# Attention of 16 heads: one shared list of steps, or a written order for each engine

### What is the reference?

```python
q = jnp.einsum('bim,ghmd->bghid', x, w_aq)
k = jnp.einsum('bim,gmd->bgid', x, w_ak)
v = jnp.einsum('bim,gmd->bgid', x, w_av)
q = _rope(q)
k = _rope(k)
s = jnp.einsum('bghid,bgjd->bghij', q * qk_mult, k * qk_mult)
s = s - INF_APPROX * mask          # mask = (i < j)
p = jax.nn.softmax(s, axis=-1)
o = jnp.einsum('bghij,bgjd->bghid', p, v)
r = jnp.einsum('bghid,ghdm->bim', o, w_ao)
...
x = x + 0.5 * _L0_ffn_ref(_layernorm(x), ...)
x = x + _L0_attn_ref(_layernorm(x), ...)
x = x + 0.5 * _L0_ffn_ref(_layernorm(x), ...)
```

### Which lines change?

`head_plan` and its helpers are gone. In their place stand four tables of text, one for each of TensorE (PE), VectorE (DVE), ScalarE (ACT) and GpSimd (POOL), each with the steps of `body`, `next`, `edge` and `last` in the order in which that engine takes them; `steps_of` turns the text into steps ("+" marks work for the next head). What a step does on an engine, its semaphores, the banks and the buffers are unchanged, and no step is added or left out. The three transpose banks are now handed out in TensorE's order. The opening of the attention keeps its shared list.

```diff
@@ -723,21 +723,9 @@
 ITEMS = CHUNKS
 ADDS = 2 * BLOCKS
 SLOTS = 3
-FLUSH = 1
-LAG = 2
 ROWS = NB * BLOCKS
 
 
-def cut(sizes, first=0):
-
-    return [range(first + sum(sizes[:q]), first + sum(sizes[:q + 1])) for q in range(len(sizes))]
-
-
-
-
-BESIDE = (1, 1, 2, 4)
-BESIDE_EDGE = (2, 1, 1, 1, 2, 1, 1, 1, 2, 1, 1, 2)
-GROUPS = [cut((1, 1, 1, 1)), cut((2, 2, 2, 2)), cut((3, 3, 3, 3)), cut((3, 3, 2, 0), sum(BESIDE))]
 STATS = 8
 
 
@@ -759,134 +747,71 @@
     return NB * i * (i + 1) // 2 + j
 
 
-def head_plan():
...
-    return body, {kind: tail(kind) for kind in ("next", "edge", "last")}
+PE_ORDER = {
+    "body": """S4.0 S4.1 T0.0 T0.1 S5.0 T0.2 S5.1 V0.0 T0.3 S6.0 S6.1 S7.0 S7.1 V0.1 S8.0 V0.2 S8.1 V0.3 S8.2 T1.0
+             T1.1 T1.2 S9.0 S9.1 S9.2 V1.0 T1.3 S10.0 R0.0 S10.1 S10.2 R0.1 V1.1 S11.0 T1.4 V1.2 S11.1 T1.5 V1.3
+             S11.2 V1.4 T1.6 S12.0 T1.7 V1.5 S12.1 S12.2 V1.6 V1.7 S12.3 T2.0 T2.1 T2.2 S13.0 V2.0 S13.1 T2.3
+             S13.2 S13.3 V2.1 V2.2 T2.4 T2.5 R1.0 S14.0 S14.1 S14.2 S14.3 V2.3 R1.1 T2.6 V2.4 T2.7 V2.5 T2.8
+             S15.0 V2.6 S15.1 S15.2 T2.9 S15.3 V2.7 T2.10 V2.8 T2.11 V2.9""",
+    "next": """V2.10 T3.0 T3.1 V2.11 XQ0+ XQ1+ R2.0 R2.1 V3.0 T3.2 T3.3 XQ2+ V3.1 T3.4 V3.2 T3.5 XQ3+ V3.3 T3.6
+             V3.4 T3.7 V3.5 T3.8 S0.0+ V3.6 T3.9 V3.7 T3.10 V3.8 T3.11 V3.9 T3.12 V3.10 T3.13 V3.11 T3.14 V3.12
+             T3.15 V3.13 V3.14 V3.15 S1.0+ S2.0+ S3.0+ R3.0 R3.1""",
+    "edge": """T3.0 V2.10 T3.1 V2.11 XK0+ XK1+ V3.0 T3.2 XK2+ XK3+ R2.0 XQ0+ R2.1 XQ1+ T3.3 V3.1 V3.2 T3.4 T3.5
+             V3.3 T3.6 XQ2+ V3.4 T3.7 V3.5 V3.6 XQ3+ V3.7 T3.8 T3.9 U0+ T3.10 V3.8 T3.11 U1+ V3.9 T3.12 V3.10
+             T3.13 V3.11 U2+ V3.12 T3.14 T3.15 U3+ V3.13 V3.14 V3.15 XV0+ XV1+ XV2+ XV3+ R3.0 S0.0+ S1.0+ S2.0+
+             S3.0+ R3.1""",
+    "last": """T3.0 V2.10 V2.11 T3.1 T3.2 V3.0 T3.3 V3.1 V3.2 T3.4 T3.5 V3.3 R2.0 R2.1 T3.6 V3.4 T3.7 V3.5 T3.8
+             V3.6 T3.9 V3.7 T3.10 V3.8 T3.11 V3.9 T3.12 V3.10 T3.13 V3.11 T3.14 V3.12 T3.15 V3.13 V3.14 V3.15
+             R3.0 R3.1""",
+}
+DVE_ORDER = {
+    "body": """S4.0 S4.1 T0.0 S5.0 S5.1 T0.1 S6.0 S6.1 S7.0 T0.2 S7.1 T0.3 S8.0 WO S8.1 S8.2 T1.0 O0 S9.0 S9.1 S9.2
+             T1.1 T1.2 S10.0 N1 T1.3 S10.1 R0.0 S10.2 R0.1 S11.0 S11.1 T1.4 S11.2 T1.5 T1.6 T1.7 S12.0 S12.1
+             S12.2 S12.3 T2.0 O1 S13.0 T2.1 T2.2 S13.1 S13.2 S13.3 T2.3 T2.4 WQ+ S14.0 S14.1 S14.2 T2.5 S14.3
+             R1.0 R1.1 T2.6 T2.7 S15.0 N2 T2.8 S15.1 S15.2 S15.3 T2.9 T2.10 T2.11""",
+    "next": """O2 T3.0 T3.1 R2.0 XQ0+ XQ1+ N3 R2.1 T3.2 T3.3 T3.4 YQ0+ YQ1+ T3.5 XQ2+ XQ3+ T3.6 T3.7 T3.8 YQ2+
+             S0.0+ T3.9 T3.10 T3.11 T3.12 T3.13 T3.14 T3.15 YQ3+ S1.0+ O3 S2.0+ S3.0+ R3.0 R3.1 N0+""",
+    "edge": """WK+ T3.0 O2 N3 XK0+ XK1+ T3.1 R2.0 YK0+ T3.2 WV+ XK2+ R2.1 YK1+ T3.3 YK2+ XK3+ T3.4 T3.5 XQ0+ T3.6
+             YK3+ T3.7 XQ1+ YQ0+ T3.8 T3.9 XQ2+ T3.10 T3.11 YQ1+ T3.12 T3.13 XQ3+ YQ2+ T3.14 T3.15 YQ3+ O3 XV0+
+             XV1+ XV2+ XV3+ S0.0+ S1.0+ S2.0+ S3.0+ R3.0 R3.1 N0+""",
+    "last": """T3.0 O2 T3.1 T3.2 T3.3 T3.4 T3.5 R2.0 R2.1 N3 T3.6 T3.7 T3.8 T3.9 T3.10 T3.11 T3.12 T3.13 T3.14
+             T3.15 O3 R3.0 R3.1""",
+}
+ACT_ORDER = {
+    "body": """T0.0 E4.0 T0.1 T0.2 E4.1 E5.0 E5.1 E6.0 E6.1 T0.3 E7.0 E7.1 O0 T1.0 E8.0 E8.1 T1.1 T1.2 E8.2 E9.0
+             T1.3 E9.1 E9.2 E10.0 E10.1 E10.2 T1.4 T1.5 E11.0 E11.1 T1.6 T1.7 E11.2 O1 T2.0 E12.0 E12.1 T2.1
+             E12.2 T2.2 E12.3 T2.3 E13.0 T2.4 E13.1 E13.2 E13.3 T2.5 T2.6 E14.0 T2.7 E14.1 E14.2 E14.3 T2.8 T2.9
+             T2.10 E15.0 T2.11 E15.1""",
+    "next": """T3.0 O2 E15.2 XQ0+ T3.1 E15.3 XQ1+ T3.2 T3.3 YQ0+ T3.4 T3.5 YQ1+ XQ2+ XQ3+ T3.6 T3.7 T3.8 YQ2+ T3.9
+             T3.10 T3.11 T3.12 E0.0+ T3.13 YQ3+ T3.14 T3.15 O3 E1.0+ E2.0+ E3.0+""",
+    "edge": """T3.0 T3.1 E15.2 O2 E15.3 XK0+ T3.2 XK1+ YK0+ XK2+ YK1+ XK3+ T3.3 YK2+ T3.4 XQ0+ T3.5 YK3+ T3.6 T3.7
+             XQ1+ YQ0+ XQ2+ T3.8 T3.9 T3.10 YQ1+ T3.11 YQ2+ U0+ XQ3+ T3.12 T3.13 U1+ YQ3+ T3.14 U2+ T3.15 U3+ O3
+             XV0+ XV1+ XV2+ XV3+ E0.0+ E1.0+ E2.0+ E3.0+""",
+    "last": """T3.0 O2 T3.1 T3.2 T3.3 E15.2 E15.3 T3.4 T3.5 T3.6 T3.7 T3.8 T3.9 T3.10 T3.11 T3.12 T3.13 T3.14 T3.15
+             O3""",
+}
+POOL_ORDER = {
+    "body": """""",
+    "next": """XQ0+ XQ1+ XQ2+ XQ3+""",
+    "edge": """XK0+ XK1+ XK2+ XK3+ XQ0+ XQ1+ XQ2+ XQ3+""",
+    "last": """""",
+}
+
+
+def steps_of(text):
+
     plan = []
...
+    for word in text.split():
+        nxt = int(word.endswith("+"))
+        word = word.rstrip("+")
+        if word[0] == "W":
+            plan.append(("W" + word[1], (), nxt) if word[1] in "OQ" else ("WKV", (word[1],), nxt))
+        elif word[0] in "XY" and word[1] != "V":
+            plan.append((word[0], (word[1], int(word[2:])), nxt))
         else:
...
+            what = "XV" if word[0] == "X" else word[0]
+            plan.append((what, tuple(int(n) for n in word[len(what):].split(".")), nxt))
+    return plan
 
 
 def opening_plan():
@@ -925,8 +850,7 @@
     def sem(name):
         return top.enter_context(nc.semaphore(f"at_{name}"))
 
-    body, tails = head_plan()
-    uses = {kind: bank_uses(body + tail) for kind, tail in tails.items()}
+    uses = {kind: bank_uses(steps_of(PE_ORDER["body"] + " " + PE_ORDER[kind])) for kind in ("next", "edge", "last")}
 
     last = [("T", (BLOCKS - 1, ROWS - 1)), ("R", (BLOCKS - 1, 0)), ("R", (BLOCKS - 1, 1))]
     assert all(len(u) % SLOTS == 0 and u[-SLOTS:] == last for u in uses.values())
@@ -984,8 +908,9 @@
 
         XG = BLOCKS * (1 + H)
 
-        def walk(eng, steps):
-
+        def walk(eng, order, steps):
+
+            body, tails = steps_of(order["body"]), {kind: steps_of(order[kind]) for kind in ("next", "edge", "last")}
             steps(opening_plan(), "next", 0, 0, 0)
             with eng.Fori(0, G - 1) as g:
                 with eng.Fori(0, H - 1) as h:
@@ -1079,7 +1004,7 @@
                         pool.wait_ge(x_cos, n + 1)
                         pool.tensor_tensor(turned[:, r, :], turned[:, r, :], swapped[:, r, :], ALU.add).then_inc(x_turned, 1)
 
-            walk(pool, steps)
+            walk(pool, POOL_ORDER, steps)
 
         @block.scalar
         def _(act):
@@ -1138,7 +1063,7 @@
                         act.wait_ge(pv_done, hh * ITEMS + item_no(which[0], NB * (which[0] + 1) - 1) + 1)
                         nc.scalar.activation(ot[:, 0, :], o_bank[:, :], ACT.Copy).then_inc(o_hi, 1)
 
-            walk(act, steps)
+            walk(act, ACT_ORDER, steps)
 
         @block.tensor
         def _(pe):
@@ -1263,7 +1188,7 @@
                                                 wo[:, wi, :], start=m == 0, stop=m == 2)
                         ins.then_inc(r_banked, 1)
 
-            walk(pe, steps)
+            walk(pe, PE_ORDER, steps)
 
         @block.vector
         def _(dve):
@@ -1385,7 +1310,7 @@
                                                            x[:, tt + t, :], ALU.mult, ALU.add)
                         ins.then_inc(r_added, 1)
 
-            walk(dve, steps)
+            walk(dve, DVE_ORDER, steps)
 
 
 def program(nc, x_in, w_aq, w_ak, w_av, w_ao, w_cls, bias, w_gate_up, w_down, cos, sin, out):
```

More of the change, by code:

```diff
@@ L759, in item_no @@
     return NB * i * (i + 1) // 2 + j
-def head_plan():
-    plan = []
[L766 to L875, removed]
-        else:
[L877 to L887, removed]
-    return body, {kind: tail(kind) for kind in ("next", "edge", "last")}
```

### Where does the old version spend its time?

One profiled execution on the slowest core, in us unless ns is written; L12 is line 12 of the kernel. 1 busy time (PEld: TensorE's weight loads), 2 busy tenths in 40 slices (PEclk: granted clock), 3 DMA queues, 4 the chain that ended last, 5 costly groups with the idle time before them and its releaser, 6 DMA issues. The chain is left out here.

```text
span 1749.3 us, 28497 instructions
## 1 busy us (share of the span) xinstructions
PE 1537.6 (88%) x9034; PEld 1258.3 (72%) x9034; DVE 1266.5 (72%) x2760; ACT 986.9 (56%) x2436; POOL 384.8 (22%) x323
## 2 busy tenths in 40 slices
PE   7781699999999999999999999999999999988870
PEld 4660478788877787878777878787788888776650
DVE  6524777878787878778778778787878787866524
ACT  2120466666666666666666666667666666652220
POOL 1684312020205020202040202102211202000783
PEclk9796799999999999999999999999999999997795
DMA  9787100000000000000000000000000000008788
GB/s 317 201 197 183 63 7 1 6 0 6 0 7 7 8 1 6 0 6 7 7 2 7 3 3 3 3 7 7 4 4 4 3 3 0 1 2 284 201 192 221
DMA packets 85759, 86.87 MB, mean 50 GB/s; under 512 B 8481, under 2 KB 83361, under 8 KB 85409
## 3 DMA queue, kind: packets, MB, share of 16 engines
q1 hardware_dynamic: 73376, 67.87, 12.2%
q0 software_dynamic: 12288, 17.83, 5.5%
HBM read 56.82 MB, written 28.87 MB: 49 GB/s over the span
## 5 line engine op out<-in xcount | busy, mean ns | idle before, releaser
L1248 PE MATMUL at_o<-at_pt,at_vv 128*128 128x512 f32 (+3 forms) x1920 | 516.1, 387 | 23.1 <-DVE at_pt L1370 20.7
L1135 ACT ACTIVATE at_pt<-at_t 128x512 fp32r<-128x512 f32 (+3 forms) x640 | 334.3, 533 | 328.6 <-PE at_t L1235 326.9
L1370 DVE TENSOR_TENSOR at_pt<-at_t,at_pt 128x512 fp32r<-128x512 f32 (+3 forms) x640 | 381.6, 607 | 121.7 <-ACT at_pt L1135 118.1
L1221 PE MATMUL at_s<-at_kt,at_qt 128*128 128x512 f32 (+3 forms) x1920 | 446.1, 368 | 23.1 <-ACT at_prob L1128 17.8
L1128 ACT ACTIVATE at_prob<-at_s,at_neg_max 128x512 f32<-128x512 f32 (+3 forms) x640 | 393.3, 629 | 46.6 <-DVE at_neg_max L1352 24.3
L1221 PEld LDWEIGHTS at_s<-at_kt,at_qt 128*128 128x128 f32 x1920 | 331.8, 189 | 99.8 <-ACT at_prob L1128 43.7
L1347 DVE TENSOR_REDUCE at_row_max<-at_s 128x1 f32<-128x512 f32 (+2 forms) x576 | 337.6, 619 | 34.7 <-PE at_s L1221 23.9
L1077 POOL TENSOR_TENSOR at_swapped<-at_swapped,at_sin 128x512 f32<-128x512 f32 x80 | 106.3, 1329 | 1103.8 <-ACT at_swapped L1105 1103.8
L1248 PEld LDWEIGHTS at_o<-at_pt,at_vv 128*128 128x128 f32 x1920 | 304.2, 190 | 57.6 <-issue 21.2
L1235 PE MATMUL at_t<-ident,at_prob 128*128 128x128 f32 x2176 | 335.9, 273 | 0.7 <-ACT at_prob L1128 0.7
L1235 PEld LDWEIGHTS at_t<-ident,at_prob 128*128 128x128 f32 x2176 | 255.3, 141 | 42.3 <-issue 1.2
(11 more groups left out here) (150 smaller groups left out, 1313.0 us busy)
## 6 DMA issues: line engine op xcount, KB each, us to landing
ffn_wgu<-in_L_ffn_w_gate_up_dram SPq DMA_DIRECT2D x16, 1024.0 KB, 6.9
ffn_acc_dram<-zeros SPq DMA_DIRECT2D x6, 2176.0 KB, 16.9
ffn_acc<-ffn_acc_dram SPq DMA_DIRECT2D x24, 512.0 KB, 8.8
ffn_wd<-in_L_ffn_w_down_dram SPq DMA_DIRECT2D x16, 512.0 KB, 9.1
ffn_row_dram<-ffn_xn SPq DMA_DIRECT2D x8, 512.0 KB, 7.8
x<-in_L_attn_x_dram SPq DMA_DIRECT2D x4, 512.0 KB, 5.9
at_wq_raw<-in_L_attn_w_aq_dram SPq DMA_DIRECT2D x16, 128.0 KB, 2.1
at_wo_raw<-in_L_attn_w_ao_dram SPq DMA_DIRECT2D x16, 128.0 KB, 2.0
```

The costliest lines, as they stand in the source:

```text
L1135: nc.scalar.activation(pt[:, item_no(i, j) % SLOTS, 0, c0:], t_bank[bank_of(kind, (what, which))][:, c0:], ACT.Copy).then_inc(t_hi, 1)
L1221: ins = pe.matmul(out, qt[:, qi, a * P:(a + 1) * P], kt[:, ki, k0:k1], start=m == 0, stop=m == 2 and ch < i)
L1248: ins = pe.matmul(o_bank[:, c0:], vv[:, vi, j, :], pt[:, slot, pi, c0:], start=m == 0 and j == 0, stop=m == 2 and j == NB * (i + 1) - 1)
L1370: dve.tensor_tensor(pt[:, slot, 1, c0:], t_bank[bank_of(kind, (what, which))][:, c0:], pt[:, slot, 0, c0:].bitcast(F32), ALU.subtract).the ...
```

### What were the times without the change?

| | |
|---|---|
| time, median of 3 | 1747.83 us (1746.76 to 1752.28) |
| the profiled execution: time, span | 1751.03 us, 1749.3 us |
| TensorE, busy | 1537.6 us (88%) |
| TensorE, weight loads | 1258.3 us (72%) |
| VectorE, busy | 1266.5 us (72%) |
| ScalarE, busy | 986.9 us (56%) |
| GpSimd, busy | 384.8 us (22%) |

### What was predicted before the run?

TensorE's gaps were taken to bound the heads, at most 56.8 us. Savings of 1.6 to 2 us in each of 16 heads plus 2 to 3 us at three group ends gave 32 to 40 us: 1714 us expected, range 1700 to 1744.

### What happened to the run time?

The kernel now needs 3.2% less time.

The changed kernel takes 1692.82 us (median; 1689.47 to 1695.82), beside 1749.71 us for the kernel before: ratio 0.9678, 95% interval 0.9662 to 0.9694. It is 57 us faster, about as much as all the listed idle time that the earlier trace rows add up to.

A forecast was written before the change was run, and what follows sets the result against it.

The forecast's parts named there:

- that TensorE's gaps bound the heads: Heads inside attention: TensorE busy 77.07 of 80 us, so only its gaps can shrink, 2.9 us in a plain head.
- a value product that waits for a split: TensorE's 1.03 us gap after three transposes; three 512-wide score matmuls now stand between, such a triple listed with 0.93 us.
- a score chunk that waits for an exponential: TensorE's 0.71 us gap; a third transposed item goes ahead, and ScalarE takes the exponentials earlier than the second copy.
- an output projection that waits for the split of O: TensorE's 0.59 us gap; three score chunks now stand in front instead of one, an estimated 1.4 us.
- some 1.6 to 2 us of each of 16 heads: Main term of the sum: time saved in every attention head by moving work into TensorE's gaps.
- the ceiling, 3.2%: TensorE's idle time before its three attention groups over the whole execution, 23.1 + 23.1 + 10.6 = 56.8 us, as the most winnable.
- the three score chunks now in front of the output projection: Work moved before the output projection, estimated at 1.4 us by widths of 768 columns against 512.
- 2 to 3 us more: Extra saving at each of three group ends, where new keys are projected, on top of the per-head saving.
- The strongest way to the other side: An engine keeping its own order blocks on one late step, TensorE runs dry; about 1760 us; slower given 0.13.

### Why was the prediction right in its mechanism and wrong in its size?

The main cause of the 57 us: TensorE paces the attention, and before the change it stood still five times in each plain head, 4.0 us in all, counted by the starts of its matmuls. Its new order has other work ready in those places, and the orders of ScalarE and VectorE deliver what that work needs in time; one wait of 0.73 us is left. A plain head went from 80.64 to 77.10 us, a head that ends a group from 97.6 to 93.7 us, and the attention from 1393.5 to 1336.2 us, 57 us like the medians of the whole kernel.

**Right: that TensorE's gaps bound the heads, and that the moved steps close them.** The prediction named three: a value product that waits for a split, a score chunk that waits for an exponential, an output projection that waits for the split of O. All three are gone from the plain heads; the 0.73 us stand before the score chunk that was put in front of the value product. With three of TensorE's moves undone and all else left as changed, waits of 0.39 us (score chunk), 1.38 us (value product) and 0.79 us (output projection) came back in a plain head and the kernel took 1726.88 us in place of 1692.82, which is 34 of the 57 us. (Not all of it is the moves' own: the value product then waited for the output's bank, which VectorE's new order frees later, and no longer for the split.) For the score chunk the prediction gave two reasons, a transposed tile more in front of it and an earlier exponential. Each is worth about half: its wait of 0.88 us was 0.45 us in the kernel before with the tile moved on TensorE, and 0.39 us in the changed kernel with the tile moved back (the other moves of these two runs lie elsewhere in the head).

**Wrong: the sum, "some 1.6 to 2 us of each of 16 heads".** A typical plain head gained 3.5 us, and the twelve together 40.0 us, where this term gives 19 to 24. It failed in two ways. First, it counted the three largest gaps and took them as partly closed, where two more (a score chunk's and an output projection's, 0.42 and 0.17 us as listed) closed as well: by the starts of matmuls the three named gaps gave 2.2 us and the two others 1.1 us, and TensorE's listed idle time in a plain head fell from 2.92 to 0.48 us. Second, it took listed idle time for all there is to gain, 56.8 us before three groups of matmuls as "the ceiling, 3.2%". The listed idle time fell by 41 us in the attention (74.0 to 33.0 us), and the rest came out of time listed as busy: 1319.5 to 1303.3 us for the same 7744 matmuls, 1.10 us in a plain head. That the gain equals the "ceiling" is chance: 18.8 us of those 56.8 are still there. A wait is listed only from where the matmul before it is shown to end. The value product's wait was listed with 1.03 us, but its first matmul began 1.31 us after the last transpose, in place of some 0.03 us; each of the five waits was listed short by about 0.2 us. The Trainium skill, "Perfetto Trace Analysis", section "Identifying the Most-Contended Engine", says that matmul busy time is no good measure of how near a kernel is to its limit, because pipelined matmuls look smaller in the trace. That it is no good measure, this trace bears out: the weight-load time in the attention stayed (1092.6 and 1099.0 us), while the matmul busy time shrank with the waits. The page's reason does not fit here: with waits covered by records, the busy time was too large.

A smaller slip of the sum: the three score chunks now in front of the output projection were taken as 768 columns, an estimated 1.4 us. In the trace they are 256, 384 and 512 columns wide, 1152 in all, and take 1.92 us; that wait of 0.79 us is gone whole.

**The group ends: too large a term, and the last head too small a one.** "2 to 3 us more" was forecast for each group's end, on top of what a plain head gains. Measured are 3.9 us in all, 0.4 us more than a plain head's; two waits on value products, 1.0 and 0.6 us from start to start, stand there now. The forecast for such a head as a whole, 3.6 to 5 us, holds the 3.9 us by luck, for its two errors cancel. The last head, put down with 1.6 to 2 us, gained 5.6 us: a value product that waits there for the output's bank was listed with 2.38 us before and 0.52 us after.

**The strongest way to the other side did not happen, but it was real.** It was that an engine with its own order stands in front of one late step while its next one is ready. In the changed kernel the three orders fit each other well enough that the time fell. With one or two of them exchanged it rose: TensorE's new order as one list for all engines, 1822 us; the old list on TensorE alone (and one pair of steps moved on ScalarE), 1842 us; ScalarE alone put back on a shared list, 1801 us; VectorE alone, 2043 us. All four are slower than the kernel with one list for all that was there before, 1750 us. The last two show the mechanism step by step. With ScalarE put back, it stood 2.40 us in front of two copies, and for the last 1.1 us of them the exponential behind had its maximum; TensorE then stood 0.70 us for that exponential. With VectorE put back, it stood 1.57 us in front of a split while a maximum could have been taken, ScalarE then 1.74 us for that maximum, TensorE 1.13 us for the exponential. The Trainium skill, "PSUM — Partial Sum Buffer", section "Engine vs sequencer instructions", says that the queues of ScalarE and VectorE are strictly first in, first out; the three waits show what that costs here.

**What the prediction left out: that TensorE's moves need the other two orders.** It priced the gaps by what stands in front of them on TensorE, and spoke of ScalarE's order for the score chunk alone. Three such moves made in the kernel before on TensorE alone saved only 9.7 us: the wait in front of the value product moved to the score chunk put ahead of it (1.28 to 1.22 us), because ScalarE still took the exponential late, 0.97 us after the first copy of that block began, where the changed kernel takes it after 0.50 us.

Left open: whether some other single list would do as well. The one that was tried was built from TensorE's new order by the rules of the old list; no search over lists was made. No run isolates the 23 us that remain beside the 34: the other two gaps of a plain head, the group ends and the last head. It was also not shown how the gain divides among ScalarE's and VectorE's orders, for neither works without the other.

### What carries over to other kernels?

When one engine paces a stretch, list its waits in one period, and for each ask what independent work of that same engine could stand in front of it; then check on the other engines that what this work needs comes earlier too, or the wait only moves. Orders of engines that wait for each other are one design: exchanging one of them can cost more than all of them gained (108 us for ScalarE's and 350 us for VectorE's here, against 57). And idle time of TensorE as listed is not the most that can be won, since each short wait is partly covered by the record of the matmul before it: compare starts of matmuls.

### What did the runs show of the hardware?

With VectorE alone put back on a shared list (2042.78 us) the granted clock of TensorE fell to half inside the plain heads. In the kernel before it stayed at 1.00 in every stretch of 80 us there. Each plain head of that variant has a wait of TensorE of 2.80 us and one of 2.42 us. Three stretches, the first two right after the 2.80 us wait of one head and of the next, the third right after a wait of 2.42 us (from:to and length; busy us of PE, PEld, DVE, ACT, POOL; then clock, DMA, GB/s):

```profile
812.20:815.40 3.20, 3.20 (x14) 3.10 (x15) 2.25 (x5) 0.00 (x0) 2.52 (x2) 0.50 0.00 0
909.10:912.30 3.20, 3.20 (x24) 3.02 (x25) 2.60 (x6) 0.43 (x1) 2.54 (x3) 1.00 0.00 0
836.10:839.30 3.20, 3.20 (x10) 2.41 (x10) 1.14 (x3) 0.38 (x1) 0.00 (x0) 0.50 0.00 0
```

And the twelve matmuls of the output projection that end the 2.80 us wait in these two heads:

```profile
812.12 2.93 PE L1188 MATMUL at_t<-at_wo,at_ot 128*128 128x256 f32 x12 [2.80 <-DVE at_ot L1300]
908.99 1.70 PE L1188 MATMUL at_t<-at_wo,at_ot 128*128 128x256 f32 x12 [2.80 <-DVE at_ot L1300]
```

A clock of 0.50 is 1.2 GHz. Where it fell, TensorE paid for the wait a second time: 2.93 us for matmuls that take 1.70 us at 1.00. It did not fall each time: of the twelve plain heads it fell at the end of the 2.80 us wait in six, and at the end of the 2.42 us wait in eleven. What decides between them, no run shows. The five waits of a plain head before the change, 1.28 us at most, had no such price: the granted clock was 1.00 there.
